# Entry to the soft experts by pairs of chunks instead of by whole halves

## The edit

The norm "n1", the mean squares and the RMS norm are called for chunks 0 and 1 and then for chunks 2 and 3, inside the `soft_` functions. Chunk 0 alone is scaled and split, and its four column blocks are computed in banks 0, 1, 4 and 5. On VectorE the shifts and scales of blocks 0 to 3 stand between the norms of chunks 2 and 3, the row maximum and the copy of pair 0. The scaling and splitting of chunk 1 stands behind the first dispatch copy, block 4 is computed behind the first two up-projections, its Exp and `scale` move behind the first pair's GELUs, and the scaling of chunks 2 and 3 moves to the end of the first turn of the loop.

```diff
--- before.py
+++ after.py
@@ -96,7 +96,8 @@
 EVENTS = [chunked("load") + staggered(False) + chunked("rwkv", "n0", "attn0", "n1", "ffn", "n2", "conv"),
           chunked("ssm", "mlp", "n3", "attn1", "n4", "moe", "n5")]
 
-NORMS = [staggered(True) + chunked("lnf", "n0", "n1", "rms", "n2", "ln1", "lns"), chunked("ln2", "n3", "n4", "n5")]
+ENTRY = [(n, g) for two in ((0, 1), (2, 3)) for n in ("n1", "rms") for g in two]
+NORMS = [staggered(True) + chunked("lnf", "n0") + ENTRY + chunked("n2", "ln1", "lns"), chunked("ln2", "n3", "n4", "n5")]
 CENTERED = [[n for n in names if n[0] != "rms"] for names in NORMS]
 
 INNER = [[n for n in names if n[0] not in ("n0", "n1", "n2", "n3", "n4", "n5")] for names in NORMS]
@@ -316,8 +317,8 @@
                 nc.vector.scalar_tensor_tensor(seqs("hp", g), by_seq(A(g)), w, by_seq(flat("rs", g)),
                                                ALU.mult, ALU.mult).then_inc(normed, 1)
 
-        def outer_norm_vector(dve, i, name, keep=False):
-            for g in range(G):
+        def outer_norm_vector(dve, i, name, keep=False, chunks=EVERY):
+            for g in chunks:
                 dve.wait_ge(rstd_done, nm(i, name, g))
                 if keep:
                     nc.vector.tensor_tensor(xin_(g), A(g), flat("rs", g), ALU.mult)
@@ -952,7 +953,7 @@
             return part[:, (p % 2) * CH:(p % 2 + 1) * CH]
 
         def columns_bank(n):
-            return banks[3 + n if 1 <= n <= 3 else 2]
+            return banks[(0, 1, 4, 5)[n] if n < SC else 2]
 
         def x1_(p):
             return x1_hi[:, (p % 2) * HID:(p % 2 + 1) * HID]
@@ -996,30 +997,33 @@
         def by_step(ap):
             return ap.rearrange("p (n t) -> p n t", t=SEQ)
 
-        def rms_tensor(pe, i):
-            for g in range(G):
+        def mean_square_tensor(pe, i, chunks):
+            for g in chunks:
                 pe.wait_ge(squared, nm(i, "rms", g))
                 nc.tensor.matmul(B(g), W("mean"), flat("sq", g), start=True, stop=True).then_inc(var_done, 1)
 
-        def rms_scalar(act, i):
-            for g in range(G):
+        def mean_square_scalar(act, i, chunks):
+            for g in chunks:
                 act.wait_ge(x_ready, ev(i, "n1", g))
                 nc.scalar.activation(flat("sq", g), x_(g), ACT.Square).then_inc(squared, 1)
-            for g in range(G):
+
+        def rms_scalar(act, i, chunks):
+            for g in chunks:
                 act.wait_ge(rms_clamped, i * G + g + 1)
                 nc.scalar.activation(flat("rs", g), flat("rs", g), ACT.Ln, scale=RMS_SCALE).then_inc(ln_logged, 1)
-            for g in range(G):
+            for g in chunks:
                 act.wait_ge(ln_logged, nm(i, "rms", g))
                 nc.scalar.activation(flat("rs", g), flat("rs", g), ACT.Exp, scale=-0.5).then_inc(rstd_done, 1)
 
-        def rms_vector(dve, i):
-            for g in range(G):
+        def clamp_vector(dve, i, chunks):
+            for g in chunks:
                 dve.wait_ge(var_done, nm(i, "rms", g))
                 nc.vector.tensor_scalar(flat("rs", g), B(g), RMS_EPS ** 2 / P, None, ALU.max).then_inc(rms_clamped, 1)
-            for g in range(G):
-                dve.wait_ge(rstd_done, nm(i, "rms", g))
-                nc.vector.scalar_tensor_tensor(flat("sq", g), x_(g), gx[:, :], flat("rs", g),
-                                               ALU.mult, ALU.mult).then_inc(normed, 1)
+
+        def rms_vector(dve, i, g):
+            dve.wait_ge(rstd_done, nm(i, "rms", g))
+            nc.vector.scalar_tensor_tensor(flat("sq", g), x_(g), gx[:, :], flat("rs", g),
+                                           ALU.mult, ALU.mult).then_inc(normed, 1)
 
         def soft_tensor(pe, i):
             def rows(p):
@@ -1027,6 +1031,8 @@
                 pe.wait_ge(xn_split, i * (2 * G) + (2 * (p // G) + 2))
                 if p >= 1:
                     pe.wait_ge(ec_done, fp(i, p - 1))
+                else:
+                    pe.wait_ge(ed_arg, fp(i, 1))
                 product(banks[1][:, :], xn, se_hi[:, :], lo, se_lo[:, :]).then_inc(f_logits, 1)
                 if p >= 1:
                     pe.wait_ge(x1_split, fp(i, p - 1))
@@ -1037,8 +1043,10 @@
             def columns(n):
                 q, chunk = n // SC, slice(P * (n % SC), P * (n % SC) + P)
                 pe.wait_ge(xn_split, i * (2 * G) + (2 * q + 2))
-                if n >= 4:
-                    pe.wait_ge(ed_arg, fp(i, 0 if n == 4 else n - 1))
+                if n == SC:
+                    pe.wait_ge(edt_split, fp(i, 0))
+                elif n > SC:
+                    pe.wait_ge(ed_arg, fp(i, n - 1))
                 if n >= AHEAD:
                     pe.wait_ge(edt_split, fp(i, n - AHEAD))
                 product(columns_bank(n)[:, :], se_hi[:, chunk], xn_group(xn_hi, q), se_lo[:, chunk],
@@ -1046,7 +1054,8 @@
 
             def turn_dispatch(p):
                 pe.wait_ge(ed_scaled, fp(i, p // G * SC + SC - 1))
-                pe.wait_ge(ed_arg, fp(i, min(p + AHEAD - 1, PAIRS - 1)))
+                if p >= 1:
+                    pe.wait_ge(ed_arg, fp(i, min(p + AHEAD - 1, PAIRS - 1)))
                 for c in range(SC):
                     m = nc.tensor.transpose(banks[2][:, P * c:P * c + P], ed_pair(p, c), W("ident"))
                 m.then_inc(ed_turned, 1)
@@ -1070,7 +1079,7 @@
                 if n >= 3:
                     pe.wait_ge(gelu_done, fn(i, n - 3))
                 else:
-                    pe.wait_ge(ed_arg, fp(i, n + 1))
+                    pe.wait_ge(rms_clamped, i * G + G)
                 product(banks[4 + n % 3][:, :], turned(dispatch_hi, p)[rows, P * c:P * c + P], x1_(p)[rows, :],
                         turned(dispatch_lo, p)[rows, P * c:P * c + P], x1_lo(p)[rows, :]).then_inc(h_done, 1)
 
@@ -1101,13 +1110,16 @@
                                          start=(c == 0), stop=(c == SC - 1))
                 m.then_inc(f_out, 1)
 
-            pe.wait_ge(normed, inn(i, "rms", G - 1))
-
+            center_tensor(pe, i, "n1", "attn0", (0, 1))
+            variance_tensor(pe, i, "n1", (0, 1))
+            center_tensor(pe, i, "n1", "attn0", (2, 3))
+            mean_square_tensor(pe, i, (0, 1))
+            variance_tensor(pe, i, "n1", (2, 3))
             for n in range(SC):
                 columns(n)
+            mean_square_tensor(pe, i, (2, 3))
             rows(0)
             rows(1)
-            columns(SC)
             turn_dispatch(0)
             turn_combine(0)
             for p in range(PAIRS + 1):
@@ -1115,6 +1127,8 @@
                     if p < PAIRS:
                         up(p, 2 * c)
                         up(p, 2 * c + 1)
+                    if c == 0 and p == 0:
+                        columns(SC)
                     if c == 0 and p + 1 < PAIRS:
                         turn_combine(p + 1)
                     if c == 1 and p + AHEAD < PAIRS:
@@ -1160,12 +1174,21 @@
                     act.wait_ge(acc_done, fn(i, n - 4))
                 nc.scalar.activation(h_(n), banks[4 + n % 3][:, :], ACT.Gelu).then_inc(gelu_done, 1)
 
-            for n in range(SC):
-                columns(n)
+            square_scalar(act, i, "n1", (0, 1))
+            rstd_scalar(act, i, "n1", (0, 1))
+            mean_square_scalar(act, i, (0, 1))
+            square_scalar(act, i, "n1", (2, 3))
+            rms_scalar(act, i, (0, 1))
+            rstd_scalar(act, i, "n1", (2, 3))
+            mean_square_scalar(act, i, (2, 3))
+            columns(0)
+            columns(1)
+            rms_scalar(act, i, (2, 3))
+            columns(2)
+            columns(3)
             softmaxes(0)
+            copy_turned(0)
             softmaxes(1)
-            columns(SC)
-            copy_turned(0)
             for p in range(PAIRS + 1):
                 for k in range(STEPS):
                     if k == 2 and p + 1 < PAIRS:
@@ -1177,6 +1200,8 @@
                         gelu(p, k)
                 if p + 2 < PAIRS:
                     act.preload_act_table_set("natural_log_exp_and_others")
+                    if p == 0:
+                        columns(SC)
                     if p + AHEAD < PAIRS:
                         columns(p + AHEAD)
                     softmaxes(p + 2)
@@ -1249,21 +1274,29 @@
                 dve.wait_ge(f_out, fp(i, p))
                 nc.vector.tensor_tensor(xp, xp, banks[0][:, 0:P], ALU.add).then_inc(f_added, 1)
 
+            outer_norm_vector(dve, i, "n1", chunks=(0, 1))
+            clamp_vector(dve, i, (0, 1))
+            rms_vector(dve, i, 0)
             split(0)
+            outer_norm_vector(dve, i, "n1", chunks=(2, 3))
+            shift(0)
+            shift(1)
+            scale(0)
+            shift(2)
+            clamp_vector(dve, i, (2, 3))
+            scale(1)
+            shift(3)
+            row_max(0)
+            scale(2)
+            split_up(0)
+            scale(3)
+            copy_turned(0)
+            row_max(1)
+            invert(0)
+            rms_vector(dve, i, 1)
             split(1)
```

(23 more changed lines are left out.)

## The computation

```python
def rms_norm(t, gamma):
    n = jnp.maximum(jnp.linalg.norm(t, axis=-1, keepdims=True), EPS)
    return t / n * jnp.sqrt(t.shape[-1]) * gamma

# x = layernorm(x + attention), without weights, then
xn = rms_norm(x, gamma_x)                      # (batch, 64, 128)
se = rms_norm(slot_embeds, gamma_slot)         # 8 experts x 64 slots
logits = jnp.einsum('bsd,etd->bset', xn, se)
dispatch = jax.nn.softmax(logits, axis=1)      # over the 64 steps of a sequence
slots = jnp.einsum('bsd,bset->betd', xn, dispatch)
h = jax.nn.gelu(slots @ w1, approximate=False)
processed = h @ w2
combine = jax.nn.softmax(logits.reshape(b, s, e * t), axis=-1)   # over the 512 slots
out = jnp.einsum('bnd,bsn->bsd', processed.reshape(b, e * t, d), combine)
```

## The kernel as it stood

| what | before |
|---|---|
| time, median of 3 | 1918.59 us (1916.66 to 1918.78) |
| profiled execution | 1916.64 us, span 1914.7 us |
| PE busy | 1617.3 us (84%) |
| VectorE (DVE) busy | 1243.3 us (65%) |
| ScalarE (ACT) busy | 1139.3 us (60%) |
| chain that ended last | PE 53%, DVE 20%, issue 13%, ACT 10% |

### Its profile

How to read it: one execution, slowest core, us unless ns; L and a number is a source line. 1 busy time by engine, 2 the same in 40 slices (tenths; PEclk the granted TensorE clock), 3 DMA queues, 4 the chain that set the end, 5 groups by cost and what they waited for, 6 DMA issues and landing times.

```text
span 1914.7 us, 26060 instructions
## 1 busy us (share of the span) xinstructions
PE 1617.3 (84%) x9064; PEld 755.1 (39%) x9064; DVE 1243.3 (65%) x1959; ACT 1139.3 (60%) x1994; POOL 161.5 (8%) x116
## 2 busy tenths in 40 slices
PE   4888887797799997689888779779999779788978
PEld 1333333354445542233333326445554225443543
DVE  6898885585655426699888568555543659534953
ACT  4777765365477764377776536557776346534653
POOL 0000000272000000000000037100000003000300
PEclk8999998999799998799999889889999799999999
DMA  4000000000000003000000000000000000100000
GB/s 155 1 18 1 19 1 0 1 2 2 1 1 1 1 12 113 1 1 18 6 13 1 0 1 2 1 0 1 1 1 21 23 23 2 45 23 1 2 1 23
DMA packets 7761, 25.79 MB, mean 13 GB/s; under 512 B 848, under 2 KB 1104, under 8 KB 6992
## 3 DMA queue, kind: packets, MB, share of 16 engines
q1 hardware_dynamic: 7632, 24.07, 3.5%
HBM read 18.83 MB, written 4.19 MB: 12 GB/s over the span
## 4 chain that ended last, share of the span: by engine, by line
PE 53%; DVE 20%; issue 13%; ACT 10%; POOL 3%; DVEq 0%; DMA 0%; ACTq 0%; POOLq 0%; SPq 0%
PE banks_upper L1084 7%; PE banks_upper L288 6%; PE banks_lower L283 5%; DVE b_m L520 4%; PE banks_upper L939 3%; PE banks_upper L399 2%; DVE b_mx L565 2%; ACT b_rs L298 2%; PE banks_lower L1100 2%; PE banks_upper L740 2%; PE banks_upper L941 2%; PE banks_lower L727 2%; PE banks_lower L1453 2%; ACT b_rs L301 2%; PE banks_lower L399 2%
## 5 line engine op out<-in xcount | busy, mean ns | idle before, releaser
L399 PE MATMUL banks_lower<-b_m,layer_weights 128*128 128x512 f32 x448 | 229.0, 642 | 65.7 <-DVE b_m L520 63.0
L283 PE MATMUL banks_lower<-x,wts 128*128 128x512 f32 x288 | 162.4, 693 | 66.8 <-DVE x L611 26.6
L1161 ACT ACTIVATE b_vs<-banks_upper 128x512 f32<-128x512 f32 x256 | 139.5, 600 | 106.2 <-PE banks_upper L941 105.8
L293 ACT ACTIVATE b_sq<-banks_lower 128x512 f32<-128x512 f32 x144 | 83.3, 595 | 181.1 <-PE banks_lower L283 181.1
L288 PE MATMUL banks_upper<-b_sq,wts 128*128 128x512 f32 x288 | 147.5, 636 | 22.8 <-ACT b_sq L293 22.8
L399 PEld LDWEIGHTS banks_lower<-b_m,layer_weights 128*128 128x128 f32 x448 | 85.6, 199 | 194.2 <-DVE b_m L520 104.5
L1084 PE MATMUL banks_upper<-b_vs,b_m 128*64 128x512 f32 x512 | 138.8, 616 | 0.5
L298 ACT ACTIVATE b_rs<-banks_upper,wts 128x512 f32<-128x512 f32 x144 | 98.9, 687 | 51.1 <-PE banks_upper L288 51.1
L283 PEld LDWEIGHTS banks_lower<-x,wts 128*128 128x128 f32 x288 | 56.7, 213 | 159.0 <-DVE x L611 41.4
L520 DVE SCALAR_TENSOR_TENSOR b_m<-b_sq,layer_weights,b_hp 128x512 f32<-128x512 f32 x160 | 110.1, 747 | 0.0
L837 POOL TENSOR_TENSOR b_m<-b_m,b_sq 128x512 f32<-128x512 f32 x8 | 9.9, 1273 | 1045.2 <-DVE b_sq L872 1045.2
(11 more groups left out here) (291 smaller groups left out, 3475.3 us busy)
## 6 DMA issues: line engine op xcount, KB each, us to landing
layer_weights<-layer_w SPq DMA_DIRECT2D x8, 836.5 KB, 5.5
context<-ctxT SPq DMA_DIRECT2D x4, 1024.0 KB, 8.8
wts<-w SPq DMA_DIRECT2D x1, 2300.0 KB, 13.7
x_in<-xT SPq DMA_DIRECT2D x8, 256.0 KB, 6.1
outT<-x SPq DMA_DIRECT2D x8, 256.0 KB, 2.1
kept<-x_in SPq DMA_DIRECT2D x4, 256.0 KB, 2.4
residual<-x SPq DMA_DIRECT2D x4, 256.0 KB, 2.1
b_kp<-x SPq DMA_DIRECT2D x4, 256.0 KB, 2.3
```

The source lines that it names most:

```text
L283: nc.tensor.matmul(A(g), W("center"), x_(g), start=True, stop=True).then_inc(centered, 1)
L293: nc.scalar.activation(flat("sq", g), A(g), ACT.Square).then_inc(squared, 1)
L399: return nc.tensor.matmul(out, lwt[l % 2][:, LW[name]:LW[name] + P], rhs, start=start, stop=stop)
L1161: nc.scalar.activation(h_(n), banks[4 + n % 3][:, :], ACT.Gelu).then_inc(gelu_done, 1)
```

## A guess before measuring

The entry was taken as a latency chain across engines, the pair loop as bound by TensorE. 13.5 - 2.5 - 2.7 = 8.3 us a half, 16.6 us for two, made 1902 us, between 1893 and 1909.

## Timing with the edit

New time over old: 0.9877, so faster.

| | before | after |
|---|---|---|
| time, median | 1918.68 us (1916.66 to 1919.22, 4 runs) | 1894.02 us (1889.53 to 1901.26, 4 runs) |
| profiled execution | 1916.64 us, span 1914.7 us | 1893.33 us, span 1891.3 us |
| PE busy | 1617.3 us (84%) | 1599.5 us (85%) |
| VectorE busy | 1243.3 us (65%) | 1242.1 us (66%) |
| ScalarE busy | 1139.3 us (60%) | 1139.0 us (60%) |

The ratio to the kernel before is 0.9877, 95% interval 0.9859 to 0.9895. Busy time of VectorE and ScalarE hardly moved: the same work is done in another order. TensorE's fell by 17.8 us with the same 9064 matmuls, at a mean granted clock of 0.945 instead of 0.93. The time after spreads over 11.7 us, against 2.6 us before.

The account below looks back on a forecast made before the run.

Parts of the forecast that it names:

- What bounds the entry: Before the first up-projection: latencies across engines, 44.8 us a half; the TensorE-bound loop keeps time saved there unless it gets new waits.
- First up-projection 13.5 us earlier: Entry of a half: about 20 VectorE passes and four reciprocals, 14.7 us, then 2.6 us; start near 490 instead of 503.3.
- 2.5 us given back for block 4: First turn: TensorE waits for chunk 1's scaling and split and computes block 4 behind two up-projections, losing about 2.5 us.
- 2.7 us given back in the second turn: End of first turn: 3.0 us more VectorE work ahead of the first sum's scaling stalls TensorE's combines some 2.7 us.
- The sum of a half: Each half, net: 13.5 - 2.5 - 2.7 = 8.3 us gained.
- 16.6 us for the kernel, 1902 us: Whole kernel: two halves at 8.3 us each save 16.6 us, making 1902 us.
- The way to the other side: First turns: waits hold the clock at 0.50 one more pair, losing 13 us a half, 1928 us; slower: chance 0.03.

## Afterwards

### Why the total came out near, and where its terms were off

Times of one half are counted here from its first centring matmul, with which the norm ahead of the soft experts begins. The lead is how much earlier than in the kernel before the same matmul comes, so counted.

**What bounds the entry.** The prediction said that the entry is a chain of latencies across engines while the pair loop is bound by TensorE, so that time taken from ahead of the first up-projection stays. That held, as long as the loop's new losses are taken off. The way from the first centring matmul to the first up-projection went from 44.82 to 30.03 us, the same in both halves to 0.01 us, and of these 14.8 us 9.4 remained at the last scaled sum (244.63 to 235.21 us).

**Main cause of the outcome.** The kernel went from 1918.68 to 1894.02 us, 24.7 us. Of the 23.4 us by which the profiled span fell, 18.8 are the two entries with their loops, and those come mainly from running chunk 0's column softmax while the norms of chunks 2 and 3 are still being made. With that overlap kept, but block 4 and chunk 1 put back ahead of the first dispatch copy, a half gained 7.6 of the 9.4 us and the kernel took 1898.63 us. With the deferral kept, but the norms of all four chunks first, a half gained 2.0 us and the kernel took 1914.23 us. Both kept the RMS scalings of chunks 2 and 3 out of the entry (1.4 us of VectorE), so the split is good to about that. In the shorter entry TensorE's clock was also higher, 0.89 on average instead of 0.74; how much of the gain is owed to that no run separates.

**First up-projection 13.5 us earlier.** It was 14.8 us. The path was right: VectorE worked without a gap from 472.6 to 486.6 us through the 20 passes and four reciprocals that the prediction had counted behind the norms, and the dispatch copy followed. The 1.3 us of difference come of three terms that were all a little large. The list began 13.7 us behind the first centring matmul where 14.0 were reckoned; it took 14.0 us instead of 14.7, as some passes start before the one ahead has ended (a pass of 0.69 us at 481.59 us, the next at 482.20); and the transposes and copies behind it took 2.3 us instead of 2.6, the clock being 1.00 from 486.95 us on.

**2.5 us given back for block 4.** It was 1.2 us. This is the price of waiting for chunk 1's scaling and split and of computing block 4 behind the first up-projections. From the first two up-projections to the next two the lead shrank from 14.8 to 13.6 us; the wait for chunk 1's split was 1.52 us, and the matmuls around it ran at full clock where those of before ran at half.

**2.7 us given back in the second turn.** This term was too small, for it had the wait alone in it and put the slower clock behind it at nothing. The mechanism of the wait was right: two RMS scalings and block 4's scale stand in VectorE's list ahead of the first sum's scaling, and the next combines need its bank. TensorE waited 2.12 us, less than the 2.7 forecast. But behind the wait its granted clock fell (0.76 over 7.1 us): four combines took 1.54 us instead of 1.08, and from them to the next four it took 4.66 us instead of 2.93, another 1.7 us. The term measured 4.2 us (the lead fell from 13.6 to 9.4 us). With the two RMS scalings and the scales of blocks 4 and 5 spread over the second turn, the wait and the slow clock were gone and the half was 3.9 us shorter. With block 4's scale alone out of that place (and block 4 back in the entry) the wait was 0.56 us. The Trainium skill, "TensorE: Matmul & The Clock Gate", Part 1, says that the throttled state is the default and that activity releases it. The drop behind the wait agrees in kind; the wait of 1.52 us at the first turn's start had no drop behind it, the clock being 1.00 from 488.9 to 507.8 us.

**The sum of a half.** 14.8 - 1.2 - 4.2 = 9.4 us, against 8.3 predicted. The lead at the first up-projection was put 1.3 us too low, the price of block 4 1.3 us too high and that of the second turn 1.5 us too low, so that the errors partly cancel; that the half came out within 1.1 us is in part luck.

**16.6 us for the kernel, 1902 us.** The measured median of 1894.02 us is 8 us lower. 2.2 us of that are the two entries with their loops. 4.6 us in the profiled executions lie outside the stage: the sum took two entries and their loops and put everything else at nothing, and that step failed. The remaining 1.2 us are the difference between medians and profiled executions. So 1894.02 lies only 1 us inside the predicted 1893 to 1909, and 4.6 of the 8 us to 1902 had no term. In the state-space stage of each half the eight input projections took 3.70 us at a granted clock of 1.00 instead of 6.66 at 0.55, and the stage's remainder another 1.1 us less; in the second half's RWKV layers 3.2 us were given back again, and the first half's entry began 0.4 us later. What sets this isn't settled. With 19.5 us of VectorE passes put ahead of the first half the projections stayed at 3.70 us, and the untouched RWKV stretch took 354.0 instead of 347.0 us in the profiled execution, the slowest of six. The same page of the Trainium skill, "TensorE: Matmul & The Clock Gate", Part 1, calls the slow stretch at a kernel's start "run-variable". The changed kernel agrees in kind: its four executions took 1889.53 to 1901.26 us, and the slowest had a mean granted clock of 0.939 where the other three had 0.945; that is the clock of the whole execution, and no row here shows the start by itself. That each kernel has the same duration of the projections in both halves shows that it is no chance of the moment; whether the order of the work or its position against the clock's changes fixes it stays open.

**The way to the other side.** A half clock held for a whole further pair, which would have made 1928 us, didn't come: the clock was 1.00 from the first up-projection to the wait in the second turn, and again from 514.6 us to the last scaled sum. The risk was of the right kind and of smaller size.

### What to carry to other kernels

At the entry to a stage that one engine bounds, start the first unit's chain while the other units are still being prepared: the variant that kept this overlap kept 7.6 of 9.4 us a half here, and the one that only pushed work behind the first products kept 2.0. Deferred work goes into some engine's in-order list; look for what stands behind it that frees a buffer, and put it into gaps that the trace shows there, as the same two RMS scalings and two scales cost 3.9 us more at the end of the first turn than spread over the second. When the bounding engine waits, count the slower clock that may follow as well as the wait: here 1.7 us behind one of 2.12.

### What was not expected of the hardware

- A change in one stage went with another granted clock in an untouched one some 250 us later: eight 128x512 matmuls took 6.66 us before and 3.70 us after, with the same 3.13 us idle time ahead of them and at the same distance from the last scaled sum, and the same in both halves. With the norms of all chunks first they took 5.40 us. What links the two isn't shown.
- The time of unchanged code differed by more than some of the gains weighed here: the RWKV stretch took 347.0 us in one profiled execution and 354.0 us in another, at clocks of 0.93 and 0.91, and the first centring matmul stood between 458.5 and 462.9 us in the five kernels that are the same up to there. Saving 3.9 us in each half by a better order moved the whole median by 2.9 us only, inside a spread of 12 us.
